# Second router of a GNN and mixture-of-experts kernel: order of its loads, where the output copy is awaited, and which engine fills the gate weights

## The diff under test

SyncE issues the biases first (`c.eb`, then the columns `c.eb1`), then `c.e2`, and the output copy last. The router's phase waits for the biases alone; `c.e2` and the output copy have semaphores in an outer phase around both stages, and are awaited by the first second product and by the first write of the expert stage. The lanes lie in a buffer of their own and no longer in `c.x`. The gate weights are put into the slots by ScalarE, one block at a time, and not by VectorE, half of the blocks at once. The lanes and slots of the two choices share one buffer, so the second choice waits until TensorE has read the half of the first.

```diff
-        lanes = c.x[:, :, :].rearrange("p b d -> p (b d)").rearrange("p (q b k) -> p q b k", q=2, k=P)
+        lanes = sb("x_lanes", [P, NB, P], F32)
-        slots = sb("x_slots", [P, 2, NB, 2, MT], F32)
+        slots = sb("x_slots", [P, NB, 2, MT], F32)
...
         @block.sync
         def _(s):
-            s.dma_start(out[0:(NB - 1) * P, :].rearrange("(b p) d -> p b d", p=P), c.x[:, 0:NB - 1, :]).then_inc(stored, 16)
-            s.dma_start(out[(NB - 1) * P:sh.N, :], c.x[0:sh.LAST, NB - 1, :]).then_inc(stored, 16)
-            for e in range(X):
-                s.dma_start(c.e2[:, e, :, :], ew2[e, :, :].rearrange("(h p) n -> p h n", p=P)).then_inc(e_in, 16)
             s.dma_start(c.eb[:, :], eb2.rearrange("e n -> (e n)").partition_broadcast(P)).then_inc(b_in, 16)
-            s.wait_ge(b_in, 16)
             with nc.allow_non_contiguous_dma(reason="the biases as columns"):
                 for e in range(X):
-                    s.dma_start(c.eb1[:, e, :], eb1[e, :].rearrange("(f p) -> p f", p=P)).then_inc(e_in, 16)
-            s.wait_ge(e_in, 32 * X)
-            s.wait_ge(stored, 32)
+                    s.dma_start(c.eb1[:, e, :], eb1[e, :].rearrange("(f p) -> p f", p=P)).then_inc(b_in, 16)
+            for e in range(X):
+                s.dma_start(c.e2[:, e, :, :], ew2[e, :, :].rearrange("(h p) n -> p h n", p=P)).then_inc(c.e2_in, 16)
+            s.dma_start(out[0:(NB - 1) * P, :].rearrange("(b p) d -> p b d", p=P),
+                        c.x[:, 0:NB - 1, :]).then_inc(c.out_filled, 16)
+            s.dma_start(out[(NB - 1) * P:sh.N, :], c.x[0:sh.LAST, NB - 1, :]).then_inc(c.out_filled, 16)
+            s.wait_ge(b_in, 16 * X + 16)
...
         @block.gpsimd
                 g.wait_ge(tiled, z + 1)
+                if q:
+                    g.wait_ge(mapped, z - 1)
...
         @block.tensor
                 t.wait_ge(laned, z + 1)
                 t.wait_ge(numbered, z + 1)
+                t.wait_ge(weighed, z + 1)
                 for b in range(half[z % 2], half[z % 2 + 1]):
-                    ins = t.matmul(psI[:, 0:2 * MT], lanes[:, q, b, :], slots[:, q, b, :, :].rearrange("p o m -> p (o m)"),
+                    ins = t.matmul(psI[:, 0:2 * MT], lanes[:, b, :], slots[:, b, :, :].rearrange("p o m -> p (o m)"),
                                    start=(q == 0 and b == 0), stop=(q == 1 and b == NB - 1))
-            ins.then_inc(owned, 1)
+                ins.then_inc(mapped, 1)
...
         @block.scalar
+            for z in range(4):
+                q = z // 2
+                a.wait_ge(tiled, z + 1)
+                if q:
+                    a.wait_ge(mapped, z - 1)
+                for b in range(half[z % 2], half[z % 2 + 1]):
+                    ins = a.activation(slots[:, b, 1, :], tiles[:, b, :], ACT.Copy, scale=wts[:, b, q:q + 1])
+                ins.then_inc(weighed, 1)
...
         @block.vector
-                if q == 0:
-                    v.wait_ge(stored, 32)
...
                     if q:
                         v.wait_ge(numbered, z + 1)
+                        v.wait_ge(weighed, z + 1)
...
-                    wb = wts[:, lo:hi, q:q + 1].to_broadcast([P, w, MT])
-                    v.wait_ge(tiled, 2 * q + z + 1)
-                    v.tensor_tensor(slots[:, q, lo:hi, 1, :], tiles[:, lo:hi, :], wb, ALU.mult).then_inc(laned, 1)
+                    if q:
+                        v.wait_ge(mapped, z + 1)
+                    v.tensor_tensor(lanes[:, lo:hi, :], rowb, lane[:, q, lo:hi, :].to_broadcast([P, w, P]),
+                                    ALU.is_equal).then_inc(laned, 1)
...
             def second_product(n, j, e):
+                if isinstance(n, int) and n == 0:
+                    t.wait_ge(c.e2_in, 16 * X)
...
                 if n:
                     g.wait_ge(sent[1 - n % 2], 16 * ((n + 1) // 2))
+                else:
+                    g.wait_ge(c.out_filled, 32)
...
-        gate1(nc, sh, c, dram, eb1, eb2, ew2, out)
-        experts1(nc, sh, c, dram, out)
+        with Phase(nc) as both:
+            c.e2_in, c.out_filled = both.sem("e2_in"), both.sem("out_filled")
+            gate1(nc, sh, c, dram, eb1, eb2, ew2, out)
+            experts1(nc, sh, c, dram, out)
```

More of the change, by code:

```diff
@@ L1855, in gate1 @@
         names = ("x_b_in", "x_step", "x_marked", "x_ranked", "x_to_exp", "x_exp", "x_iota")
-        stored = sem("x_stored")
         b_in, step, marked, ranked, to_exp, exp_done, iota_done = (sem(n) for n in names)
-        e_in = sem("x_e_in")
-        laned, owned, tiled, numbered = sem("x_laned"), sem("x_owned"), sem("x_tiled"), sem("x_numbered")
+        laned, mapped, tiled, numbered = sem("x_laned"), sem("x_mapped"), sem("x_tiled"), sem("x_numbered")
+        weighed = sem("x_weighed")
         half = (0, NB // 2 + 1, NB)
@@ L1883, in _ @@
                 g.wait_ge(tiled, z + 1)
+                if q:
+                    g.wait_ge(mapped, z - 1)
                 nb = num[:, lo:hi].rearrange("p (b o) -> p b o", o=1).to_broadcast([P, hi - lo, MT])
-                g.tensor_tensor(slots[:, q, lo:hi, 0, :], tiles[:, lo:hi, :], nb, ALU.mult).then_inc(numbered, 1)
+                g.tensor_tensor(slots[:, lo:hi, 0, :], tiles[:, lo:hi, :], nb, ALU.mult).then_inc(numbered, 1)
         @block.tensor
@@ L1971, in _ @@
                     rowb = c.row[:, :].rearrange("p (o k) -> p o k", o=1).to_broadcast([P, w, P])
-                    v.tensor_tensor(lanes[:, q, lo:hi, :], rowb, lane[:, q, lo:hi, :].to_broadcast([P, w, P]), ALU.is_equal)
-                    wb = wts[:, lo:hi, q:q + 1].to_broadcast([P, w, MT])
-                    v.wait_ge(tiled, 2 * q + z + 1)
-                    v.tensor_tensor(slots[:, q, lo:hi, 1, :], tiles[:, lo:hi, :], wb, ALU.mult).then_inc(laned, 1)
+                    if q:
+                        v.wait_ge(mapped, z + 1)
+                    v.tensor_tensor(lanes[:, lo:hi, :], rowb, lane[:, q, lo:hi, :].to_broadcast([P, w, P]),
+                                    ALU.is_equal).then_inc(laned, 1)
             after(v.memset(eno[:, :], 0.0))
@@ L1982, in _ @@
             after(v.tensor_scalar(spare[:, :], c.part[:, :], float(sh.N), None, ALU.add))
-            v.wait_ge(owned, 1)
+            v.wait_ge(mapped, 4)
             v.tensor_copy(c.tok_w[:, :], psI[:, MT:2 * MT])
```

## The computation

```python
def _L1_ffn_ref(x, Wg, bg, W1, b1, W2, b2):     # x: normalized rows, E = 8, H = 1024
    gate_logits = xf @ Wg + bg
    top_w, top_i = jax.lax.top_k(gate_logits, 2)
    top_w = jax.nn.softmax(top_w, axis=-1)
    w_dense = jnp.sum(jax.nn.one_hot(top_i, E, dtype=xf.dtype) * top_w[..., None], axis=1)
    out = jnp.zeros_like(xf)
    for e in range(E):
        h = jax.nn.gelu(xf @ W1[e] + b1[e], approximate=False)
        out = out + w_dense[:, e:e + 1] * (h @ W2[e] + b2[e])
    return out.reshape(B, L, D)
...
x = x + _L1_ffn_ref(_layernorm(x, axis=-1)[None], ...)[0]
```

## Baseline

| | before |
|---|---|
| median of 3 runs | 2729.3 us (2725.97 to 2732.56) |
| the profiled execution | 2733.75 us |
| its span in the trace | 2732.0 us |
| TensorE busy in the span | 2291.5 us (84%) |
| VectorE, ScalarE, GpSimd busy | 1289.9, 826.0, 1510.5 us |
| first instructions of the second router | 2254.5 us |
| first work of the expert stage | 2304.0 us |

### One profiled run, no edit

How to read it: one execution, slowest core, us unless ns; L and a number is a source line. 1 busy time by engine, 2 the same in 40 slices (tenths; PEclk the granted TensorE clock), 3 DMA queues, 4 the chain that set the end, 5 groups by cost and what they waited for, 6 DMA issues and landing times. The chain is left out here.

```text
span 2732.0 us, 51525 instructions
## 1 busy us (share of the span) xinstructions
PE 2291.5 (84%) x10555; PEld 1569.6 (57%) x10556; DVE 1289.9 (47%) x3586; ACT 826.0 (30%) x2370; POOL 1510.5 (55%) x1581
## 2 busy tenths in 40 slices
PE   4677787875999699698889896888899984999998
PEld 1244444444777488456666664344444444999997
DVE  6444444334676423444444442666677755222222
ACT  4655555551111246311222221011111111333332
POOL 1677777774212111277777773767777742444443
PEclk8676667667999799889999998999999996999999
DMA  2133333334777300333443434777777766211221
GB/s 60 51 100 101 98 102 102 104 104 148 230 232 231 89 9 20 95 114 116 121 117 116 121 117 96 226 237 249 221 214 214 215 145 194 35 31 32 36 34 26
DMA packets 221458, 334.93 MB, mean 123 GB/s; under 512 B 100785, under 2 KB 131077, under 8 KB 221274
## 3 DMA queue, kind: packets, MB, share of 16 engines
q0 software_dynamic: 83968, 228.83, 29.6%
q1 hardware_dynamic: 137174, 105.07, 13.4%
q10 hardware_dynamic: 260, 0.40, 0.1%
HBM read 258.97 MB, written 79.45 MB: 124 GB/s over the span
## 5 line engine op out<-in xcount | busy, mean ns | idle before, releaser
L1384 POOL DMA_INDIRECT g_grows<-table,g_idx x832 | 786.2, 945 | 339.6 <-issue 196.7
L1396 PE MATMUL g_psA<-g_grows,g_hot 128*128 128x256 f32 (+1 forms) x1664 | 674.0, 518 | 138.5 <-DMA g_grows<-table,g_idx 89.2
L1396 PEld LDWEIGHTS g_psA<-g_grows,g_hot 128*128 128x128 f32 x1664 | 288.6, 196 | 407.2 <-issue 177.4
L700 POOL DMA_INDIRECT spread_rows<-pay,placei x416 | 404.6, 972 | 139.8 <-issue 92.9
L1416 DVE TENSOR_TENSOR e<-g_psA,e 128x512 f32 x416 | 287.5, 691 | 161.4 <-PE g_psA L1396 109.8
L588 DVE TENSOR_SCALAR hot<-row,base,rec_w 128x128 bf16<-128x128 f32 x416 | 155.0, 373 | 319.0 <-DMA spread_rows<-pay,placei 300.6
L1416 DVE TENSOR_TENSOR xn<-g_psA,xn 128x256 f32 x416 | 176.2, 424 | 264.5 <-PE g_psA L1396 242.4
L630 PE MATMUL psG<-e,hotT 128*128 x1248 | 269.5, 362 | 16.7 <-ACT pay L675 3.6
L825 PE MATMUL r_psA<-r_rows,r_hot 128*128 128x256 f32 x900 | 216.9, 387 | 45.0 <-DVE r_hot L893 41.9
L2163 POOL DMA_INDIRECT out_dram<-e_y,token_to x56 | 129.2, 2307 | 216.2 <-DVE e_y L2136 214.2
L675 ACT ACTIVATE pay<-psG,rec_w 128x256 f32<-128x256 f32 x416 | 195.8, 474 | 115.5 <-PE psG L630 95.3
(11 more groups left out here) (335 smaller groups left out, 2831.0 us busy)
## 6 DMA issues: line engine op xcount, KB each, us to landing
r_rows<-spread_rows SPq DMA_DIRECT2D x225, 257.0 KB, 3.0
e<-in_L_ffn_W_dram SPq DMA_DIRECT2D x16, 1024.0 KB, 6.4
g_grows<-table,g_idx POOLq DMA_INDIRECT x832, 3.5
rec_w<-records SPq DMA_DIRECT2D x416, 2.0 KB
spread_rows<-pay,placei POOLq DMA_INDIRECT x416
table<-g_out SPq DMA_DIRECT2D x25, 256.0 KB
tokens<-g_pay SPq DMA_DIRECT2D x25, 128.0 KB
x<-in_x_dram SPq DMA_DIRECT2D x1, 3072.0 KB
```

The lines of the kernel that those rows point to most:

```text
L700: g.indirect_dma_start(dram.spread, bass.IndirectOffsetOnAxis(ap=place[:, j:j + 1], axis=0), pay[:, j, :], None, bounds_check=sh.E - 1, oo ...
L1384: g.indirect_dma_start(m.rows[:, j, :], None, m.table, bass.IndirectOffsetOnAxis(ap=m.idx[:, j:j + 1], axis=0)).then_inc(m.row_in[j], 16)
L1396: t.matmul(m.psA[:, j % m.B, 0:m.F], m.hot[:, j, :], m.rows[:, j, :], start=True, stop=True).then_inc(m.summed, 1)
```

## Forecast, written ahead of the run

SyncE's transfers were taken to bound the router's end, TensorE the rest: experts start 10.5 us earlier, less 1 us for the barrier and 1 us for the fetch, -8.5 us of 2729.3; predicted 2720.5 us, 2714.5 to 2725.5 us (8 in 10).

## Timing with the edit

Run time stayed within half a per cent, down by 0.33%.

The changed kernel takes 2721.26 us (median of 8 runs, 2718.73 to 2723.35) against 2729.31 us before (8 runs, 2725.97 to 2732.76): a ratio of 0.9967, 95% interval 0.9958 to 0.9976. The medians differ by 8.0 us; the interval of the ratio stands for 6.5 to 11.5 us. The profiled execution's span is 2721.6 us against 2732.0 us.

A forecast was written before the change was run, and what follows sets the result against it.

The forecast's parts named there:

- The main cause: End of the router's phase: bias-column loads issued only from 2295.4 us, after the list at 2293.0 us, leave 11 us without work.
- The expert stage started 10.5 us earlier: Start of the expert stage: near 2293.5 us instead of 2304.0 us, set by the later of the list and SyncE's issuing.
- SyncE's issuing would be 5 us ahead of the transfers: End of the router's phase: issuing runs about 5 us ahead of the transfers, so SyncE is free near 2293 us.
- The forecast end of the stream: DMA transfers of output copy, second weights, broadcast and bias columns, all in one stream: they end near 2298 us.
- The list would be ready near 2289 us: Router: shared buffers chain VectorE to TensorE, whose four passes of nearly 4 us follow each other; list ready near 2289 us.
- four weight products: Router: VectorE loses its four products that put gate weights into the slots, about 2 us each.
- The fetch would lose 1 us to the tail of the output copy: Start of the expert stage: first fetch of rows, some 4 us to the first matmul, meets the copy's tail, costing 1 us.
- The outer phase's barrier would cost 1 us: End of the kernel: the added phase around both stages brings a second barrier, costing 1 us.
- The expert stage would take the same time: Expert stage: TensorE sets the end, so the earlier start comes through whole; moved waits find their transfers landed.

## Looking back

### Why the prediction was right, and where a step missed

The forecast was 2720.5 us with a range of 2714.5 to 2725.5 us; the kernel took 2721.3 us, 8.0 us less than before. The time came out for the main reason given, but several terms of the sum were off and partly cancelled, and one step of the argument was wrong. Times "after the start" count from the router's first GpSimd instruction. "The list" is the list of row-and-expert pairs that the router makes and by which the expert stage fetches its rows.

**The main cause held.** The prediction said that the load of the experts' bias columns, issued only after the broadcast bias had landed, kept all engines idle at the end of the router's phase. Before the change it was issued at 2295.4 us, when the list was already ready (2293.0 us), and the expert stage began at 2304.0 us. In the changed kernel with the old order of issue put back, its wait for the broadcast bias with it, and all else left as changed, the kernel took 2728.7 us against 2728.2 us before: the whole gain was gone. But the order is only part of it. With the biases first and the waits for the second weights and the output copy put back into the router's phase, the kernel took 2726.0 us against 2728.2 us. The first matmul of the expert stage came 53.8 us after the start before the change, 53.3 us with the biases last and the waits moved, 50.0 us with the biases first and the waits put back, and 44.4 us with both changed. So the biases' place is worth 3.3 to 3.8 us by itself and 8.9 us once the waits are moved; the moved waits are worth 5.6 us once the biases are early, and at most 0.5 us while the biases come last.

**The expert stage started 10.5 us earlier, it said.** Its first fetch went out 11.2 us earlier after the router's start (38.5 instead of 49.7 us). The argument was that SyncE's issuing, and not the list of tokens, would come last. With the output copy issued only in the expert stage, so that SyncE was through at 26.4 us, the fetch went out 2.2 us earlier still, which shows that it did.

**SyncE's issuing would be 5 us ahead of the transfers and end 38.5 us after the start.** It ended 36.9 us after it, while the DMA engines were still full 5 us later and drained in another 2: it ran some 6 to 7 us ahead. From there to the experts' start the prediction gave 0.5 us; the first fetch went out 1.6 us after SyncE's last issue. One term was 1.6 us too late and the other 1.1 us too short, so that the start came out as near as it did partly by luck. The forecast end of the stream was right: predicted 43.5 us after the start, and with the moved waits put back the last transfers ran until 43 to 44 us after it.

**The list would be ready near 2289 us, since TensorE's four passes of nearly 4 us follow each other through the shared buffers.** This is the step that failed. Its number came out by luck: 2288.2 us, or 34.8 us after the start where 34.5 us was forecast. Windows of the changed kernel for the first pass, the second, and the last two together (length, busy us of PE, PEld, DVE, ACT and POOL, then granted clock, DMA share, GB/s), and its timeline around the last two:

```profile
2271.30:2276.90 5.60, 5.58 (x26) 5.60 (x27) 5.36 (x10) 2.90 (x12) 2.76 (x1) 0.50 1.10 348
2276.90:2279.90 3.00, 2.92 (x26) 2.74 (x25) 3.00 (x3) 2.58 (x12) 2.53 (x1) 0.99 1.10 347
2280.60:2287.10 6.50, 6.03 (x50) 5.70 (x50) 5.54 (x14) 2.89 (x12) 2.76 (x1) 1.00 1.10 348
```

```profile
2279.01 2.07 DVE L1977 TENSOR_TENSOR x_tiles<-x_tno,x_high 128x672 f32<-128x672 f32 x1
...
2280.59 3.13 PE L1900 MATMUL x_psI<-x_slots,x_lanes 128*128 128x112 f32 x26 [0.77 <-ACT x_slots L1914]
...
2281.11 2.89 ACT L1914 ACTIVATE x_slots<-x_tiles,x_wts 128x56 f32<-128x56 f32 x12 [0.66 <-DVE x_tiles L1977]
...
2284.15 2.90 PE L1900 MATMUL x_psI<-x_slots,x_lanes 128*128 128x112 f32 x24 [0.42 <-ACT x_slots L1914]
```

The passes took 5.6, 2.9, 3.1 and 2.9 us: the first at half the full granted clock (0.50, the 1.2 GHz level), the others at the full one (0.99 and 1.00, the 2.4 GHz level). The last two each waited for ScalarE's weights and not for a buffer, and ScalarE had waited for VectorE's marking of the tiles, which ended at 2281.1 us. Nor did the shared buffers cost anything: with the weights back on VectorE and the buffers still shared the list was ready 38.4 us after the start, against 38.5 us before the change.

So it was VectorE that held the list back up to that point; ScalarE's 2.9 us and TensorE's last 2.9 us came on top. The prediction had mis-sized what VectorE loses. It took away four weight products "of about 2 us each", 8.2 us in all, and the list came only 3.6 us earlier. The first of these products in the kernel before, and GpSimd's product beside it:

```profile
2269.47 2.98 POOL L1885 TENSOR_TENSOR x_slots<-x_tiles,x_num 128x728 f32<-128x728 f32 x1 [14.66 <-DVE x_tiles L1969]
2271.11 2.12 DVE L1975 TENSOR_TENSOR x_slots<-x_tiles,x_wts 128x728 f32<-128x728 f32 x1
```

It ended 0.8 us after GpSimd's (2273.23 and 2272.45 us), and an operation of the same size lasts 0.9 us. With GpSimd's products taken away, two VectorE operations beside them shrank from 2.06 to 0.85 us and from 1.47 to 0.36 us. By that measure more than half of each old product was waiting for GpSimd, and when it went, the next VectorE operation inherited the wait. The sum agrees: three products, 6.2 us, stood ahead of the last marking of tiles; two markings longer by 1.2 us and one step of the places longer by 1.1 us took back 3.5 us; the last marking came 2.6 us earlier (30.3 to 27.8 us after the start). The Trainium skill has the rule in "SBUF — State Buffer", section "Who interferes with whom": a VectorE instruction with two SBUF inputs contends with a GpSimd instruction that reads SBUF, and one of them waits for the other to finish. The traces agree, with the numbers above.

**ScalarE's part** was not priced by itself. With the weights back on VectorE the list came 3.5 us later, and the first matmul 0.3 us later; the time was 2719.9 us against 2728.2 us before, a gain of 8.3 us where the change brought 8.0 us; by the ratios (0.9976 and 0.9967) the order is the other way, with intervals that overlap. By the traces it is worth 0.3 us here, as SyncE's issuing and the output copy hide the rest. Where the copy is issued in the expert stage, the first fetch follows the list by 1.4 us, so an earlier list should count there; no run tests that.

**The fetch would lose 1 us to the tail of the output copy.** It lost 1.85 us (6.0 instead of 4.1 us). Sent while the whole 3 MB copy was under way it took 8.3 us, and with the copy held until the first rows had landed it took 4.1 us. This is where the remaining gain lies: held so, the first matmul came 4.0 us earlier than in the changed kernel, and the kernel took 2719.5 us against 2729.7 us before in the same session, a gain of 10.2 us against the change's 8.0 us, though the intervals overlap.

**The outer phase's barrier would cost 1 us.** From the last write's issue to the end of the span it is 9.18 us instead of 8.92: 0.3 us. The three misses (0.7 us too little on the start, 0.85 us too little on the fetch, 0.7 us too much on the barrier) add up to 0.6 us. From the router's start to the end of the span the traces differ by 9.2 us (477.5 and 468.3 us), where 8.5 us was forecast; the medians differ by 8.0 us, with an interval that holds both.

**The expert stage would take the same time.** From its first matmul to the last write it took 414.7 us instead of 414.8. Its moved waits cost nothing: the first write to the output comes 24.5 us after the first fetch, while the copy was through some 5 us after it.

### What to carry to other kernels

A phase that ends on one engine's waits ends on the slowest small load as readily as on the largest copy: put short loads that the phase needs first, and move the waits for the large ones to their first use. Here the two together brought the first matmul 9.3 us forward, the order alone 3.8 us and the moved waits alone 0.5 us, all three with the gate weights filled by ScalarE. Then look at who meets the large transfer instead: the next stage's first fetch took 6.0 instead of 4.1 us because of it, and holding the copy until that fetch had landed brought more (4.0 us) than sending the fetch 2.2 us earlier into the copy (nothing). Before work is moved off an engine because its operations look long, see whether they are long by themselves or stand behind another engine; then moving them only passes the wait on.

### What the runs showed of the hardware

- VectorE operations with two SBUF inputs that came up while a GpSimd product was reading SBUF stood still, and the profile books that time as busy: 2.06 us instead of 0.85 us for 128x672 elements, 1.47 us instead of 0.36 us for 128x200. One that had started 0.16 us before the product took 1.89 us with it and without it. ScalarE beside them made no such difference.
- Bias columns of 32 KB in all, in elements of 4 bytes, took up the equivalent of 4.5 us of all DMA engines before the change (a share of 0.58 over 5 us and 0.41 over 4 us, at 3 to 4 GB/s). The Trainium skill, "DMA: Bandwidth & Descriptors", section "Rules for kernel authors", says that a strided last dimension becomes one descriptor for each element. The trace agrees, with 8497 packets under 512 bytes between 2251 and 2307 us, where the eight loads have 8192 elements.
- A fetch of rows by GpSimd's queue took 4.1 us to the first matmul with the DMA engines empty, 4.9 and 6.0 us with the last microseconds of a copy by SyncE's queue before it, and 8.3 us with the whole of it: three arrangements with the copy in flight had their first matmul within 0.3 us of each other, wherever the fetch was sent.
- The same untouched code ahead of the router took between 2249.4 and 2255.6 us in eight traces, a spread as large as most of the effects here. Distances from the router's start agree to tenths of a microsecond where the code is the same (the list at 34.8 to 34.9 us in five traces), where the intervals of the times are some 5 us wide.
